# Squares, residual and key operands of an attention block read by VectorE from PSUM

### What does this kernel compute?

```python
q, k, v = heads(x @ Wq), heads(x @ Wk), heads(x @ Wv)      # 16 heads, q and k 16 wide, v 64 wide
qf, kf = taylor(q), taylor(k)                              # [1, x / d**.25, vec(x x^T) / sqrt(2 d)]
A = tril(qf @ kf.T)
y = (A @ v) / (sum(qf * cumsum(kf, tokens)) + 1e-12)
x = layernorm(x + merge(y) @ Wo)
C1, C2, C3 = (top3_softmax((x @ P_w.T) @ U.T) for U in (U1, U2, U3))
h = gelu(sum(C1[:, e] * (x @ W1[e].T) for e in range(12)))
x = layernorm(x + sum(C2[:, e] * (h @ W2[e].T) for e in range(12)) + C3 @ b2)
```

### What does the change do?

ScalarE squares the scores in place in PSUM, and VectorE's mask reads them there and writes `at` in SBUF. The residual sum is written back into FB in PSUM, and statistics and norm read it there; the norm becomes a `tensor_scalar` with two per-partition scalars, and the tile `res` goes. The key diagonal reads the 16 keys of a head from bank A instead of the copy `k2`; its 17th column, a constant minus the key sum, is written by a new ScalarE instruction, `key_constant`. The second column of ones in `k2` is 1.0 in place of 1.5, and the constants gain a column of threes. TensorE's waits follow: banks with scores wait for the mask (`at_ready`) and no longer for the square, bank A waits for the key diagonal (`kd_ready`) and no longer for the key copy, and FB for the norm (`x1_ready`) and no longer for the residual. On VectorE, the second mask and the norm stand earlier in the chunk's list. The declarations and constants are left out here.

```diff
         ksum = sb("ksum", [P, NH])
-        kdiag = sb("kdiag", [P, NH, NA])
+        kdiag = sb("kdiag", [P, NH, DK])
         kf = sb("kf", [P, NH, KFW])
...
         yT = sb("yT", [P, NH * DV // P, P])
-        res = sb("res", [P, D])
         stats = sb("stats", [P, 6])
...
         at_ready, k2_ready, kd_ready, kp_ready = sem("at_ready"), sem("k2_ready"), sem("kd_ready"), sem("kp_ready")
-        yn_ready, res_ready, var_ready, x1_ready = sem("yn_ready"), sem("res_ready"), sem("var_ready"), sem("x1_ready")
+        yn_ready, var_ready, x1_ready = sem("yn_ready"), sem("var_ready"), sem("x1_ready")
         dl_ready, z_ready, x_parts_ready, rw_ready = sem("dl_ready"), sem("z_ready"), sem("x_parts_ready"), sem("rw_ready")
+        ks_ready, kc_ready = sem("ksum_ready"), sem("key_const_ready")
         zsaved, wkv_ready, dve_step = sem("z_saved"), sem("wkv_parts_ready"), sem("dve_step")
...
                     if n:
-                        pe.wait_ge(k2_ready, n)
+                        pe.wait_ge(kd_ready, n)
                         pe.wait_ge(v_ready, 2 * n)
...
 
-                    pe.wait_ge(sq_ready, 2 * n + 1)
+                    pe.wait_ge(at_ready, 2 * n + 1)
                     pe.wait_ge(x_parts_ready, 2 * n + 2)
...
                     if u == 0:
-                        pe.wait_ge(sq_ready, 2 * n + 2)
+                        pe.wait_ge(at_ready, 2 * n + 2)
                         pe.wait_ge(x_parts_ready, 2 * n + 2)
...
                         if k:
-                            pe.wait_ge(res_ready, k)
+                            pe.wait_ge(x1_ready, k)
                             pe.wait_ge(st_ready, 2 * k)
...
                         pe.wait_ge(kd_ready, k + 1)
+                        pe.wait_ge(kc_ready, k + 1)
                     pe.wait_ge(kp_ready, 2 * k + b + 1)
...
                     if k < LAST:
-                        pe.wait_ge(sq_ready, 2 * (k + 1) + 2)
+                        pe.wait_ge(at_ready, 2 * (k + 1) + 2)
                     for h in (14, 15):
...
                     if k == 0:
-                        pe.wait_ge(k2_ready, 2)
+                        pe.wait_ge(kd_ready, 2)
                         project_unit(5, A)
...
                     act.wait_ge(s_done, n + 1)
-                    nc.scalar.activation(at[:, 8 * p:8 * p + 8, :],
-                                         abcd[:, 2 * p:2 * p + 2, :].rearrange("p g (j n) -> p (g j) n", j=4),
-                                         ACT.Square, bias=one_col, scale=0.25).then_inc(sq_ready, 1)
+                    pair = abcd[:, 2 * p:2 * p + 2, :]
+                    nc.scalar.activation(pair, pair, ACT.Square, bias=one_col, scale=0.25).then_inc(sq_ready, 1)
 
...
                     nc.scalar.activation(e, e, ACT.Exp).then_inc(exp_ready, 1)
+
+                def key_constant(n):
+
+                    act.wait_ge(ks_ready, n + 1)
+                    if n:
+                        act.wait_ge(dl_done, n)
+                    nc.scalar.activation(kf[:, :, DK], ksum[:], ACT.Identity, bias=three_col, scale=-1.0).then_inc(kc_ready, 1)
 
...
                     deviation(k)
+                    if n < LAST:
+                        key_constant(n)
                     take_values(n, 0)
...
                 act.wait_ge(init_g, N_INIT_G)
+                key_constant(0)
                 take_values(0, 0)
...
                     dve.wait_ge(sq_ready, 2 * n + p + 1)
-                    nc.vector.scalar_tensor_tensor(out=at[:, heads, :], in0=at[:, heads, :], scalar=1.0,
+                    nc.vector.scalar_tensor_tensor(out=at[:, heads, :],
+                                                   in0=abcd[:, 2 * p:2 * p + 2, :].rearrange("p g (j n) -> p (g j) n", j=4), scalar=1.0,
                                                    in1=mask.unsqueeze(1).broadcast_to([P, 8, P]),
...
 
+                    kb = A[:, 0:NH * DK].rearrange("p (h i) -> p h i", i=DK)
                     dve.wait_ge(k2_ready, n + 1)
-                    step(nc.vector.reduce_sum(ksum[:], k2[:, :, 0:NA], AX_X))
-                    step(nc.vector.scalar_tensor_tensor(out=kdiag[:], in0=k2[:, :, NA:2 * NA], scalar=2.0,
-                                                        in1=ksum[:].unsqueeze(2).broadcast_to([P, NH, NA]),
+                    if n:
+                        dve.wait_ge(kc_ready, n)
+                    nc.vector.reduce_sum(ksum[:], k2[:, :, 0:NA], AX_X).then_inc(ks_ready, 1)
+                    dve.wait_ge(ks_ready, n + 1)
+                    step(nc.vector.scalar_tensor_tensor(out=kdiag[:], in0=kb, scalar=2.0,
+                                                        in1=ksum[:].unsqueeze(2).broadcast_to([P, NH, DK]),
                                                         op0=ALU.mult, op1=ALU.subtract))
-                    nc.vector.tensor_tensor(kf[:, :, 0:NA], kdiag[:], k2[:, :, 0:NA], ALU.mult).then_inc(kd_ready, 1)
+                    if n:
+                        dve.wait_ge(dl_done, n)
+                    nc.vector.tensor_tensor(kf[:, :, 0:DK], kdiag[:], kb, ALU.mult).then_inc(kd_ready, 1)
 
...
                     dve.wait_ge(wo_done, k + 1)
-                    nc.vector.tensor_tensor(res[:], FB[:, 0:D], x_all[:, k], ALU.add).then_inc(res_ready, 1)
-                    dve.wait_ge(res_ready, k + 1)
-                    step(nc.vector.bn_stats(stats[:], res[:]))
+                    step(nc.vector.tensor_tensor(FB[:, 0:D], FB[:, 0:D], x_all[:, k], ALU.add))
+                    step(nc.vector.bn_stats(stats[:], FB[:, 0:D]))
                     nc.vector.bn_aggr(mv[:], stats[:]).then_inc(var_ready, 1)
...
                     step(nc.vector.reciprocal(rs[:], sd[:]))
-                    nc.vector.scalar_tensor_tensor(out=x1_all[:, k], in0=res[:], scalar=mv[:, 0:1], in1=rs[:].broadcast_to([P, D]),
-                                                   op0=ALU.subtract, op1=ALU.mult).then_inc(x1_ready, 1)
+                    nc.vector.tensor_scalar(x1_all[:, k], FB[:, 0:D], mv[:, 0:1], rs[:], ALU.subtract, ALU.mult).then_inc(x1_ready, 1)
 
...
                     mask_scores(n, 0)
+                    mask_scores(n, 1)
                     add_residual(k)
...
                         take_keys(n)
-                    mask_scores(n, 1)
+                    norm(k)
                     if k:
                         take_routes(k - 1)
-                    norm(k)
                     add_delta(k)
```

More of the change, by code:

```diff
@@ L58, in shape_constants @@
                     bias[d * NA + i] = 1.0
-    c = np.zeros((P, C_COL + 8), np.float32)
+    c = np.zeros((P, C_COL + 9), np.float32)
     c[:, 0:P] = np.eye(P)
@@ L68, in shape_constants @@
         c[32 * g:32 * g + 32, C_COL + 6 + g % 2] = 1.0
+    c[:, C_COL + 8] = 3.0
     c[:, C_COL] = bias[0:P]
@@ L97, in block_kernel @@
         wo_sb = sb("wo_sb", [P, NH * DV // P, D])
-        cst = sb("cst", [P, C_COL + 8])
+        cst = sb("cst", [P, C_COL + 9])
         ident, mask = cst[:, 0:P], cst[:, P:2 * P]
@@ L103, in block_kernel @@
         block = [cst[:, C_COL + 6 + e:C_COL + 7 + e] for e in range(2)]
+        three_col = cst[:, C_COL + 8:C_COL + 9]
         pw_sb = sb("pw_sb", [64, D])
@@ L975, in expert_weights @@
                     nc.gpsimd.tensor_tensor(lo[:, cols], w_raw[:, cols], hi[:, cols], ALU.subtract).then_inc(w_lo_ready, 1)
-                nc.gpsimd.memset(k2[:, :, DK], 1.0)
-                nc.gpsimd.memset(k2[:, :, 2 * NA - 1], 1.5).then_inc(init_g, 1)
+                nc.gpsimd.memset(k2[:, :, DK:2 * NA:NA], 1.0).then_inc(init_g, 1)
                 nc.gpsimd.memset(kf[:, :, NF:KFW], 0.0).then_inc(init_g, 1)
```

### What does the profiler show before the change?

One profiled execution on the slowest core, in us unless ns is written; L12 is line 12 of the kernel. 1 busy time (PEld: TensorE's weight loads), 2 busy tenths in 40 slices (PEclk: granted clock), 3 DMA queues, 4 the chain that ended last, 5 costly groups with the idle time before them and its releaser, 6 DMA issues.

```text
span 432.4 us, 13129 instructions
## 1 busy us (share of the span) xinstructions
PE 368.2 (85%) x5519; PEld 280.3 (65%) x5519; DVE 281.9 (65%) x860; ACT 219.0 (51%) x467; POOL 168.9 (39%) x213
## 2 busy tenths in 40 slices
PE   5589998898989898898989889895877899999963
PEld 2367777676777677677767768673665666666642
DVE  3365573937566483847648384765176899999995
ACT  1636545454635445453544634361625766666662
POOL 2051352707134360704325050532001677777751
PEclk9769999999999999999999999999699899999986
DMA  8500000001000000000000000000000000000003
GB/s 271 154 2 2 3 4 2 3 2 61 16 4 2 3 2 3 2 4 2 3 2 4 2 3 2 3 2 2 2 3 1 0 2 2 0 2 2 0 2 97
DMA packets 5074, 7.27 MB, mean 17 GB/s; under 512 B 460, under 2 KB 3736, under 8 KB 5016
## 3 DMA queue, kind: packets, MB, share of 16 engines
q1 hardware_dynamic: 5016, 6.43, 4.8%
HBM read 5.38 MB, written 1.05 MB: 15 GB/s over the span
## 4 chain that ended last, share of the span: by engine, by line
PE 45%; DVE 37%; ACT 11%; issue 4%; DMA 1%; POOL 0%; SPq 0%; DVEq 0%; ACTq 0%
DVE at L732 8%; DVE x_all L779 6%; PE abcd L275 5%; PE abcd L281 5%; PE s L346 4%; PE ef L321 4%; ACT at L543 4%; PE ef L324 4%; PE abcd L283 4%; PE abcd L282 4%; DVE kdiag L749 4%; DVE yn L725 3%; DVE sx L761 3%; ACT qx L538 2%; PE ef L333 2%
## 5 line engine op out<-in xcount | busy, mean ns | idle before, releaser
L966 POOL TENSOR_TENSOR kf<-k 128x1088 f32<-128x1088 f32 x30 | 74.2, 2494 | 185.6 <-PE abcd L361 132.7
L732 DVE SCALAR_TENSOR_TENSOR at<-at,cst 128x1024 f32<-128x1024 f32 x32 | 38.9, 1220 | 75.0 <-ACT at L543 75.0
L321 PE MATMUL ef<-st,qf 128*64 128x66 f32 x960 | 59.1, 224 | 16.3 <-DVE yn L725 15.1
L321 PEld LDWEIGHTS ef<-st,qf 128*64 128x64 f32 x960 | 51.8, 137 | 24.7 <-DVE yn L725 17.1
L324 PE MATMUL ef<-v,at 128*64 128x66 f32 x1024 | 62.0, 228 | 0.0
L531 ACT ACTIVATE qf<-abcd,cst 128x1024 f32<-128x1024 f32 x32 | 33.9, 1110 | 50.0 <-PE abcd L253 50.0
L324 PEld LDWEIGHTS ef<-v,at 128*64 128x64 f32 x1024 | 55.5, 143 | 0.1
L543 ACT ACTIVATE at<-abcd,cst 128x1024 f32<-128x1024 f32 x32 | 33.9, 1111 | 14.0 <-PE abcd L275 14.0
L623 ACT ACTIVATE prod<-abcd,mix_all 128x128 f32<-128x128 f32 x128 | 35.9, 358 | 9.6 <-PE abcd L283 8.7
L346 PEld LDWEIGHTS s<-v,kf 128*64 128x64 f32 x840 | 28.3, 142 | 17.8 <-DVE kf L752 14.4
L723 DVE TENSOR_SCALAR den<-ef 128x8 f32<-128x8 f32 x32 | 5.2, 161 | 46.2 <-PE ef L333 42.5
(11 more groups left out here) (132 smaller groups left out, 814.5 us busy)
## 6 DMA issues: line engine op xcount, KB each, us to landing
out<-x_all SPq DMA_DIRECT2D x4, 256.0 KB, 2.3
xT_all<-xT SPq DMA_DIRECT2D x1, 768.0 KB, 6.9
w_raw<-w1T SPq DMA_DIRECT2D x1, 768.0 KB, 4.4
w_raw<-w2T SPq DMA_DIRECT2D x1, 768.0 KB, 4.4
w_raw<-wkv SPq DMA_DIRECT2D x1, 640.0 KB, 5.2
wo_sb<-wo SPq DMA_DIRECT2D x1, 512.0 KB, 8.2
wqk_sb<-wqk SPq DMA_DIRECT2D x1, 256.0 KB, 2.8
xT_all<-xT SPq DMA_DIRECT2D x1, 256.0 KB, 3.9
```

The costliest lines, as they stand in the source:

```text
L321: nc.tensor.matmul(ef[half, p, c:c + VW], qf[k % 2][:, h, half], st[:, h, :], start=first, stop=False, skip_group_check=True)
L732: nc.vector.scalar_tensor_tensor(out=at[:, heads, :], in0=at[:, heads, :], scalar=1.0, in1=mask.unsqueeze(1).broadcast_to([P, 8, P]), op0= ...
L966: nc.gpsimd.tensor_tensor(out4, here, ahead, ALU.mult).then_inc(kp_ready, 1)
```

### How fast was the old version?

| | |
|---|---|
| time, median of 3 runs (range) | 435.26 us (434.05 to 435.47) |
| time of the profiled execution | 434.14 us |
| its span | 432.4 us |
| PE busy | 368.2 us (85%) |
| DVE busy | 281.9 us (65%) |
| ACT busy | 219.0 us (51%) |
| POOL busy | 168.9 us (39%) |
| chain that ended last, by engine | PE 45%, DVE 37%, ACT 11%, issue 4% |
| stretch 32 to 316 us (attention), 284 us long | PE busy 254.6, DVE 170.1, ACT 141.4, POOL 94.5 us |
| granted TensorE clock in that stretch | 0.99 |

### What did the forecast say?

VectorE's list set each chunk's second half; after the change, late value copies delay attention. Losing 0.5 us a chunk (7 over 14), 1 more in projected-unit chunks, and gaining about 2 in the last gave 441 us, range 434.5 to 446.5.

### Faster or slower?

The kernel now needs 1.4% more time.

The changed kernel takes 439.69 us (median of 4 runs, 439.4 to 441.09) against 434.65 us before (4 runs, 431.06 to 435.47): 1.014 of the time before, with a 95% interval of 1.0096 to 1.0184. It is slower, though VectorE's work shrank by an eighth.

A forecast was written before the change was run, and what follows sets the result against it.

The forecast's parts named there:

- The norm is slow: VectorE's norm takes 2.04 us, ending only after GpSimd's first key product; with one operand in PSUM, about 0.25 us.
- VectorE's list would lose 2.4 us a chunk: Cheaper norm and key diagonal shorten VectorE's list by about 2.4 us a chunk; TensorE could use only 1 us.
- Masks gain nothing from PSUM: VectorE's masks cost what they did, as no product of GpSimd runs beside them.
- The value copies start late: ScalarE's value copies wait behind the key-sum instruction, starting near 234.5 instead of 232.86; next attention starts 1.5 us late.
- The price per chunk: Second half of attention starts near 240.1 instead of 239.59: 0.5 us lost a chunk, 7 us over 14.
- Three smaller terms: Projected-unit chunks with two ScalarE copies lose 1 us in all; last chunk gains about 2; expert-weight splitting had no term.
- The rival: Early key sum keeps value copies from delaying attention; each chunk gains 1 us, 15 in all: 420 us; faster had chance 0.17.

The follow-up runs named there:

- score part alone: Kernel before, with squares in place in PSUM, masks one behind the other reading there, TensorE waiting for the mask: 438.99 us, ratio 1.0114.
- key part alone: Kernel before, with the key diagonal read from bank A and ScalarE writing the key constant ahead of the value copies: 482.48 us, ratio 1.1118.

### Why was the prediction right?

The main cause of the outcome: the change does make VectorE faster, which is worth about 21 us, and gives back more than that elsewhere. ScalarE's value copies wait behind a new instruction that needs VectorE's key sum (16.0 us), and TensorE waits for masks that hold its PSUM banks (11.7 us). The ledger is from kernels run on the chip: before 433.4; with norm, residual and key diagonal on PSUM, scores left in SBUF and value copies ahead of the key constant, 412.0 (21.4 gained); with the scores in PSUM as well, 423.7 (11.7 lost); with the key constant ahead of the value copies as well, which is the change, 439.7 (16.0 lost). 21.4 - 11.7 - 16.0 is -6.3 us; the change's own comparison, with its own timing of the kernel before, has 5.0 between the medians, and a ratio of 1.014. The 21.4 us include VectorE's new order of instructions, which was not run by itself.

Point by point:

- The norm is slow because it waits for GpSimd's running product. Shown: when GpSimd alone was made to start its products later, the unchanged norm took 352 ns in every chunk; its median was 2036 before. The Trainium skill, page "SBUF — State Buffer", section "Who interferes with whom", says that a VectorE instruction with two SBUF inputs contends with a GpSimd instruction that reads SBUF, and that the later one fully blocks. This case's trace agrees: 2.04 us beside a product, 0.35 us without one, and 0.41 us beside one with the residual in PSUM (the prediction had about 0.25).
- VectorE's list would lose 2.4 us a chunk. Right: its busy time fell by 33.7 us, 2.25 us for each of 15 chunks.
- Masks gain nothing from PSUM. Right, 1.22 us from either memory. The reason given, that no product of GpSimd runs beside them, does not hold: before the change the second mask runs to 232.38 and the product starts at 231.88. The mask, which started first, is not slowed; the product is: 2.61 us against 2.24 in the changed kernel, where both masks are done before it starts. That scores kept in PSUM cost something by holding the banks stands nowhere in the prediction: with the value copies put first, moving the scores back to SBUF gave 11.7 us. The score part alone on the kernel before cost about 5 us (439.0 against 433.9). What that costs while the value copies are late, as in the changed kernel, was not run.
- The value copies start late because they stand behind the key constant, and attention with them. Shown: with only these two swapped, the kernel took 423.7 us; with the key diagonal back on the SBUF copy and no key constant at all, 433.8 us, so the key part costs where it stands and gains when the copies come first. The estimate put the copies 5.9 us behind the first mask and attention 1.5 us later than before; the trace has 6.0, and 1.7 us.
- The price per chunk was over-sized: 0.5 us predicted, 0.27 in chunks without other work (19.23 us against 18.96). TensorE went from the start of attention to its second half in 4.6 us and not 4.9. The durations taken from before held a short wait of the state for the key diagonal (the state starts 3.95 us behind attention before, 3.74 after), and the second half starts 0.87 us behind the state's start, not the 1.04 that the state's matmuls take.
- Three smaller terms were wrong too. Chunks in which ScalarE makes two copies of a projected unit lose 0.6 us each against the other chunks of the changed kernel (19.83 against 19.23), in four steady ones 2.4 us, where 1 us in all was estimated. Chunks in which GpSimd also splits expert weights took 19.26 us before, 0.3 above the rest, and lost that; the prediction had not seen it. And the last chunk gained nothing where 2 us were expected: before, no product ran beside its norm, which took 0.35 us already. From the last scores to the end the kernel takes 124.9 us, 1.1 more than before.
- That 441 us came within 1.3 us of the measured 439.7 is in part luck. The mechanism was right, but the price per chunk was 0.23 us too high, 3.2 us over 14 chunks, and the three smaller terms together 2.7 us too low (1.4 and 3.1 too low, 1.8 too high).

The rival, that the copies come early enough and each chunk gains 1 us for 420 us, is what happens as soon as the copies are put first, less the cost of the held banks: 423.7 us.

### What carries over to other kernels?

Before a slow instruction is given other operands, look at what runs beside it on the engine that shares its path: here one more wait on GpSimd, with no instruction of VectorE changed, gave 415.4 us where the rewritten operands gave 439.7 (412.0 with the scores back in SBUF and the value copies put first). When work is cut in two and a piece handed to another in-order engine, that piece brings its wait along, and all behind it in that list waits too; put it behind what others need first (16.0 us here). And a tile that stays in PSUM to spare an engine an operand keeps its bank for longer, so ask who needs the bank next (11.7 us here).

### What did the runs show of the hardware that was not expected?

The blocking between VectorE and GpSimd goes both ways and depends on who starts first. With the residual and norm alone moved to PSUM, the first diagonal instruction slipped between two products (0.44 us), the second product, which started while it ran, took 2.46 us instead of 2.24, and the next diagonal instruction waited for the rest of that product (2.35 us). GpSimd is held by the masks as well: in ten chunks of the kernel before the first product starts 0.50 us ahead of the end of the second mask, which reads SBUF, and takes 2.60 to 2.61 us; in three late chunks it starts 1.05 us ahead and takes 3.15. With both masks done before it starts it takes 2.24, whether they read PSUM or SBUF; whether a mask that reads PSUM would hold it was not run. Such waits stand in the trace as busy time of the waiting instruction, with no idle time before it; what gives them away is the same instruction taking 0.35 us in a chunk where GpSimd is idle.

An instruction with one operand in PSUM and another in SBUF did not wait: the diagonal from PSUM took 423 to 425 ns in all 15 chunks of the changed kernel, each time with a product running. Nor did two per-partition scalars in SBUF make the norm wait: with the residual and norm alone moved to PSUM it ran inside a product in 14 chunks and took 409 to 416 ns.

A wait of TensorE can cost more than its length. With the key part alone on the old kernel, TensorE idled for 3.4 to 4.3 us a chunk ahead of attention in 13 chunks. In eleven of them it then ran at a mean granted clock of 0.59 to 0.77, between its levels of 1.2 and 2.4 GHz, up to the second half of attention, 19.8 us lost; in two, with the same 3.41 us of idle time, the clock stayed at 1.00, so the length of this wait alone does not decide. In the changed kernel it idled for 1.1 to 1.7 us at the same place and the clock stayed at 1.00 in all 13.

Reading PSUM cost the masks nothing, nor the first diagonal instruction (424 ns for 256 elements a partition, against 442 for 272 from SBUF with GpSimd held back). The norm took 0.06 us more (0.409 us against 0.352 from SBUF without GpSimd), though in another form of instruction, so that the memory's part in it is not shown. The Trainium skill, page "VectorE: DVE Perf Modes", section "The TRN2 errata", gives 120 cycles of fixed cost from PSUM and 58 from SBUF, an estimated 0.065 us of difference at 0.96 GHz; the norm's difference is near that, the masks (1.219 us both ways) do not show it.
